# Re-planning a two-pass GCN kernel: 17 slots, a halved row-sum accumulator, high digits by half blocks, x kept in SBUF

**Trace summary.** How to read it: one execution, slowest core, us unless ns; L and a number is a source line. 1 busy time by engine, 2 the same in 40 slices (tenths; PEclk the granted TensorE clock), 3 DMA queues, 4 the chain that set the end, 5 groups by cost and what they waited for, 6 DMA issues and landing times.

```text
span 1006.9 us, 14719 instructions
## 1 busy us (share of the span) xinstructions
PE 887.7 (88%) x5964; PEld 812.1 (81%) x5964; DVE 566.6 (56%) x399; ACT 584.7 (58%) x915; POOL 183.2 (18%) x173
## 2 busy tenths in 40 slices
PE   1087789789899899899989999899989999999997
PEld 0087779789889889898988898789868888888885
DVE  4111331431412462444526768989978888888885
ACT  2865135035154356666877756564388777778774
POOL 4000000000000032351225543653210000000000
PEclk9999899899999998999999999899999999999999
DMA  9999899999999999999999999699979999999960
GB/s 350 405 397 405 345 388 403 373 412 406 410 386 417 419 405 404 420 420 419 389 416 410 410 407 406 259 344 363 374 304 404 393 394 391 370 390 399 374 272 31
DMA packets 55362, 379.62 MB, mean 377 GB/s; under 512 B 6384, under 2 KB 6512, under 8 KB 10624
## 3 DMA queue, kind: packets, MB, share of 16 engines
q1 hardware_dynamic: 52704, 370.24, 91.8%
q0 software_dynamic: 2592, 8.46, 2.2%
HBM read 374.47 MB, written 4.19 MB: 376 GB/s over the span
## 4 chain that ended last, share of the span: by engine, by line
PE 59%; DMA 25%; DVE 4%; issue 4%; ACT 4%; POOL 3%; SPq 1%; ACTq 0%; DVEq 0%; POOLq 0%
PE main_ps L875 26%; DMA block_sb<-rows_adj 13%; PE main_ps L902 10%; PE main_ps L908 10%; PE main_ps L904 10%; DMA block_sb<-adj 6%; DMA guest_sb<-adj 5%; DVE low_sb L794 2%; DVE acc_sb L731 1%; ACT high_sb L1008 1%; POOL dinv_sb L1087 1%; PE turn_ps L917 1%; PE z_ps L854 1%; ACT z_sb L989 1%; ACT block_sb L978 1%
## 5 line engine op out<-in xcount | busy, mean ns | idle before, releaser
L875 PE MATMUL main_ps<-z_sb,block_sb 128*128 128x129 f32 x3040 | 361.7, 280 | 16.0 <-DMA block_sb<-adj 12.1
L875 PEld LDWEIGHTS main_ps<-z_sb,block_sb 128*128 128x128 f32 x3040 | 355.8, 197 | 19.7 <-DMA block_sb<-adj 14.3
L978 ACT ACTIVATE block_sb<-block_sb 128x2048 f32<-128x2048 f32 (+3 forms) x102 | 141.2, 1386 | 199.1 <-DMA block_sb<-rows_adj 199.0
L794 DVE TENSOR_TENSOR low_sb<-block_sb,high_sb 128x2048 fp32r<-128x2048 f32 x94 | 218.6, 2335 | 41.1 <-ACT high_sb L1008 40.9
L902 PE MATMUL main_ps<-high_sb,zhi_sb 128*128 128x512 f32 x528 | 210.6, 399 | 2.2 <-ACT high_sb L1008 1.7
L904 PE MATMUL main_ps<-high_sb,zlo_sb 128*128 128x512 f32 x528 | 207.1, 392 | 0.0
L1008 ACT ACTIVATE high_sb<-block_sb 128x2048 fp32r<-128x2048 f32 x94 | 179.3, 1916 | 43.5 <-PE main_ps L908 32.9
L765 DVE TENSOR_TENSOR total_sb<-total_sb,main_ps 128x516 f32<-128x516 f32 (+1 forms) x80 | 55.0, 689 | 211.3 <-PE main_ps L875 211.2
L908 PE MATMUL main_ps<-low_sb,zhi_sb 128*128 128x512 f32 x528 | 142.9, 392 | 0.6 <-DVE low_sb L794 0.6
L875 PE MATMUL main_ps<-z_sb,guest_sb 128*128 128x129 f32 x928 | 118.7, 290 | 19.0 <-DMA guest_sb<-adj 19.0
L875 PEld LDWEIGHTS main_ps<-z_sb,guest_sb 128*128 128x128 f32 x928 | 115.5, 206 | 21.2 <-DMA guest_sb<-adj 20.9
(11 more groups left out here) (57 smaller groups left out, 575.1 us busy)
## 6 DMA issues: line engine op xcount, KB each, us to landing
block_sb<-adj SPq DMA_DIRECT2D x189, 1024.0 KB, 8.0
block_sb<-rows_adj SPq DMA_DIRECT2D x71, 1024.0 KB, 9.3
guest_sb<-adj SPq DMA_DIRECT2D x67, 1024.0 KB, 7.6
guest_sb<-rows_adj SPq DMA_DIRECT2D x22, 1024.0 KB, 8.8
x_sb<-x SPq DMA_DIRECT2D x16, 256.0 KB, 9.0
xres_sb<-x POOLq DMA_DIRECT2D x16, 256.0 KB, 6.7
out<-y_sb POOLq DMA_DIRECT2D x16, 256.0 KB, 6.9
wT_sb<-wT SPq DMA_DIRECT2D x1, 64.0 KB, 2.3
```

Of the source, the lines that this page charges most:

```text
L794: nc.vector.tensor_tensor(low_sb[slot_of[n]][:], slot_ap(slot_of[n]), high_sb[k % STAGES][:], ALU.subtract).then_inc(low_ready, 1)
L875: mm = nc.tensor.matmul(stat_tile(pair, c), tile[:, a, c * P:(c + 1) * P], z_sb[:, j, a], start=first and a == 0 and c % 2 == 0, stop=a == ...
L978: nc.scalar.activation(piece, piece, ACT.Copy, accum_out=pieces_sb[:, s, a, which:which + 1]).then_inc(pieces_done, 1)
```

**Starting point.**

| what | value |
|---|---|
| time, median of 3 runs | 1008.38 us (1007.57 to 1011.41) |
| the profiled execution: time, span | 1008.71 us, 1006.9 us |
| busy: PE, DVE, ACT, POOL | 88%, 56%, 58%, 18% |
| moved by DMA | 379.62 MB, mean 377 GB/s |
| loads of 1 MB: blocks of adj, row pieces | 189 + 67 = 256, 71 + 22 = 93 |
| chain that ended last | PE 59%, DMA 25%, DVE 4%, issue 4%, ACT 4%, POOL 3% |
| split products: L902 matmuls / 4 | 528 / 4 = 132 |
| split on VectorE (L794), mean | 2335 ns (block slots), 2312 ns (guest slots) |

**Task.**

```python
def reference(x, adj, L0_gnn_W, L0_gnn_b):      # x 8192x128, adj 8192x8192, W 128x128, all float32
    h = jnp.maximum(_layernorm(x, axis=-1), 0.0)
    A_hat = adj + jnp.eye(8192)
    d_inv_sqrt = A_hat.sum(axis=1) ** (-0.5)
    A_norm = d_inv_sqrt[:, None] * A_hat * d_inv_sqrt[None, :]
    return x + (A_norm @ h) @ L0_gnn_W.T + L0_gnn_b
```

**Change tried.** The tables are new, with 88 blocks left to the second pass. One of three stages for high digits goes and becomes a 17th slot for loads; the two left are used as four halves, so that ScalarE, VectorE and TensorE hand on half blocks. The row-sum accumulator is half a block wide, and each block is added to it in two halves. The residual's own load of x is dropped: x stays in its buffer (relu now writes h_sb), GpSimd adds the bias and multiplies by the square root of the row total, VectorE adds it to the strip's total, and the total is scaled at the end by ScalarE. hT_sb and the two taken_sb become one carry_sb. The transposes of h wait in the plan for a load in the middle of the strip. The planner's assumed durations change too.

```diff
-STAGES = 3
+HALVES = 4
+STAGES = HALVES // 2
...
-BANDS = [6, 3, 4, 2, 2, 3, 3, 1, 2, 0, 0, 1, 0, 0, 0, 0]
-
-AHEAD = [0, 19, 41, 30, 19, 0, 1, 1, 0, 0, 0, 0, 0, 0, 0, 0]
-
-LOWER_DIGITS = [0, 0, 0, 0, 0, 0, 0, 0, 0, 0, 1, 2, 2, 7, 4, 8]
-
-KEPT_DIGITS_FROM = 8
-
-DIGITS_FROM = 5
-DIRECT_FROM = 12
+BANDS = [6, 4, 3, 1, 3, 2, 3, 1, 3, 1, 1, 2, 1, 1, 0, 0]
+
+AHEAD = [0, 13, 31, 26, 31, 3, 5, 6, 1, 2, 4, 3, 0, 0, 0, 0]
+
+LOWER_DIGITS = [0, 0, 0, 0, 0, 0, 2, 0, 0, 4, 4, 1, 0, 4, 4, 8]
+
+KEPT_DIGITS_FROM = 10
+
+DIGITS_FROM = 4
+DIRECT_FROM = 13
 
 
 ONE_SET_FROM = 8
-LONG_FROM = 8
-KEPT_FIRST, AHEAD_FIRST, MIX = False, False, 0.9
+LONG_FROM = 7
+KEPT_FIRST, AHEAD_FIRST, MIX = True, False, 0.8
...
-STAGE_END = 7
-DIGIT_ENDS = [15, 13, 11, 9, 7, 5]
-SLOTS = 16
+STAGE_END = 6
+DIGIT_ENDS = [14, 12, 10, 8, 6, 4]
+DIGIT_PAIRS = [14, 12, 10, 8, 6, 4]
+SLOTS = 17
 STAGE_AT = SLOTS - STAGES - len(DIGIT_ENDS)
 SLOT_ENDS = [ALWAYS] * STAGE_AT + [STAGE_END] * STAGES + DIGIT_ENDS
...
-            add("ACT", ("ln1", s), 2.0, (s - 1, 5), ("x", s), *([("tz", s - 2)] if s >= 2 else []))
+            add("ACT", ("ln1", s), 2.0, (s - 1, 5), ("x", s))
             add("ACT", ("ln2", s), 2.4, (s - 1, 5), ("ln1", s), ("mean", s))
-            add("ACT", ("ln3", s), 2.0, (s - 1, 5), ("scale", s))
+            add("ACT", ("ln3", s), 2.0, (s - 1, 5), ("scale", s), *([("tz", s - 1)] if s else []))
+            add("POOL", ("biased", s), 2.2, (s, 6), ("ln3", s))
...
-            add("PE", ("tz", s), 0.7, (s, 0), ("ln3", s), *([("zsc", s - 1)] if s else []))
+            mine = [k for k, load in enumerate(self.loads) if self.window(k) == s and load[3] is False]
+            add("PE", ("tz", s), 0.5, (s, 0), ("ln3", s), ("load", mine[len(mine) // 2]),
+                *([("zsc", s - 1)] if s else []))
...
+            add("POOL", ("root", s), 0.5, (s, 5), ("dinv", s), ("biased", s))
+            add("POOL", ("unscaled", s), 2.2, (s, 5), ("root", s))
+            add("DVE", ("rest", s), 0.75, (s + 1, 2), ("unscaled", s))
...
-                self.add("POOL", ("rest1", i), 2.0, (i + 4, 8), *totals)
-                self.add("POOL", ("rest2", i), 2.2, (i + 4, 7), ("rest1", i))
-                self.add("POOL", ("rest3", i), 2.2, (i + 4, 6), ("rest2", i))
-                before = [("out", e - 2)] if e >= 2 else []
-                self.add("ACT", ("scaled", e), 1.45, (n, 1), ("turn", g), *before, *([("scaled", e - 1)] if e else []))
-                self.add("DVE", ("out", e), 0.8, (n, 0), ("scaled", e), ("rest3", i), *([("out", e - 1)] if e else []))
+                before = [("scaled", e - 2)] if e >= 2 else []
+                self.add("DVE", ("out", e), 0.72, (n, 0), ("turn", g), ("fold", n - 1), *totals, *before,
+                         *([("out", e - 1)] if e else []))
+                self.add("ACT", ("scaled", e), 1.3, (n, 1), ("out", e), *([("scaled", e - 1)] if e else []))
...
-        LOAD_US, X_US, ISSUE_US, LANDED_US, SIGNAL_US = 2.52, 0.75, 2.0, 1.0, 0.12
+        LOAD_US, X_US, ISSUE_US, LANDED_US, SIGNAL_US = 2.52, 0.75, 3.5, 1.0, 0.12
+
+        OVERLAP_US = {("hi", "lo"): 1.0, ("lo", "spl"): 1.6}
...
-                        user = ("spl", self.splits[len(self.splits) - STAGES])
-                    elif kind == "lo":
-                        if self.splits[low_count] != key[1]:
+                        user = ("lo", self.splits[len(self.splits) - STAGES])
+                        last = ("spl", user[1])
+                        if last not in self.began or user not in done:
                             continue
-                        user = pair_of(key[1])
+                        first = max(first, self.began[last] + 1.0, done[user] - 1.0)
+                        user = None
...
-        acc_sb = sb("acc_sb", [P, TILES * STRIP])
+        acc_sb = sb("acc_sb", [P, 2 * STRIP])
         fold_sb = sb("fold_sb", [P, STRIP])
         x_sb = sb("x_sb", [P, 2, TILES, D])
-        hT_sb = sb("hT_sb", [P, STRIP])
-        taken_sb = sb("taken_sb", [P, 2, STRIP])
-        xres_sb = sb("xres_sb", [P, TILES, D])
+        h_sb = sb("h_sb", [P, TILES, D])
+        carry_sb = sb("carry_sb", [P, STRIP])
...
-        high_sb = [nc.alloc_sbuf_tensor_at(f"high{k}_sb", [P, TILES, STRIP], F32R,
-                                           offset=block_at + (STAGE_AT + k) * slot_bytes) for k in range(STAGES)]
...
+        def wait_carry_used(engine, kind, n):
+
+            for reader, m in plan.carried[:plan.carried.index((kind, n))][-1:]:
+                if reader == "turn":
+                    engine.wait_ge(products_turned, turn_place[m])
+                else:
+                    engine.wait_ge(projected, m + 1)
 
...
-                        sp.wait_ge(h_turned, i - 1)
+                        sp.wait_ge(rest_done, rest_place[i - 2])
...
-                mine = sum_order[s]
-                if n == mine[0]:
-                    return
-                if n == mine[1]:
-                    held = slot_ap(slot_of[mine[0]]).rearrange("p a i -> p (a i)")
+                halves = tile.rearrange("p (h a) i -> p h (a i)", h=2)
+                if n == sum_order[s][0]:
                     if s > 0:
                         dve.wait_ge(folded, s)
+                    nc.vector.tensor_tensor(acc_sb[:], halves[:, 0], halves[:, 1], ALU.add).then_inc(sums_done, 1)
                 else:
-                    held = acc_sb[:]
-                    dve.wait_ge(sums_done, sum_place[n] - 1)
-                nc.vector.tensor_tensor(acc_sb[:], held, tile.rearrange("p a i -> p (a i)"),
-                                        ALU.add).then_inc(sums_done, 1)
+                    for h in range(2):
+                        dve.wait_ge(sums_done, sum_place[n] - 2 + h)
+                        nc.vector.tensor_tensor(acc_sb[:], acc_sb[:], halves[:, h], ALU.add).then_inc(sums_done, 1)
...
-                mine = sum_order[s]
-                if len(mine) > 1:
-                    summed = acc_sb[:]
-                    dve.wait_ge(sums_done, sum_place[mine[-1]])
-                else:
-                    summed = slot_ap(slot_of[mine[0]]).rearrange("p a i -> p (a i)")
-                    if s > 0:
-                        dve.wait_ge(folded, s)
-                nc.vector.tensor_tensor(acc_sb[:, 0:2 * STRIP], summed[:, 0:2 * STRIP], summed[:, 2 * STRIP:4 * STRIP],
-                                        ALU.add).then_inc(halves_done, 1)
-                dve.wait_ge(halves_done, s + 1)
+                dve.wait_ge(sums_done, sum_place[sum_order[s][-1]])
...
-                dve.wait_ge(high_ready, k + 1)
-                nc.vector.tensor_tensor(low_sb[slot_of[n]][:], slot_ap(slot_of[n]), high_sb[k % STAGES][:],
-                                        ALU.subtract).then_inc(low_ready, 1)
+                for h in range(2):
+                    dve.wait_ge(high_ready, 2 * k + h + 1)
+                    nc.vector.tensor_tensor(low_sb[slot_of[n]][:, 2 * h:2 * h + 2], slot_ap(slot_of[n])[:, 2 * h:2 * h + 2],
+                                            high_sb[(2 * k + h) % HALVES][:], ALU.subtract).then_inc(low_ready, 1)
...
-            def output(e):
-                dve.wait_ge(outputs_scaled, e + 1)
-                dve.wait_ge(rest_done, rest_place[strip_of_output[e]])
-                nc.vector.tensor_tensor(y_sb[:, e % 2], y_sb[:, e % 2], total_sb[:, strip_of_output[e], :, 0:D],
-                                        ALU.add).then_inc(outputs_done, 1)
+            def add_rest(s):
+                dve.wait_ge(x_unscaled, s + 1)
+                wait_total(dve, s, "rest", s)
+                held = total_sb[:, s, :, 0:D]
+                nc.vector.tensor_tensor(held, held, x_sb[:, s % 2], ALU.add).then_inc(rest_done, 1)
+
+            def sum_output(e):
+                dve.wait_ge(products_turned, turn_place[finals[e]])
+                wait_total(dve, strip_of_output[e])
+                if e == 0:
+                    dve.wait_ge(folded, NS)
+                if e >= 2:
+                    dve.wait_ge(stored[e % 2], 16 * (e // 2))
+                nc.vector.tensor_tensor(y_sb[:, e % 2], total_sb[:, strip_of_output[e], :, 0:D], turn_ps[:],
+                                        ALU.add).then_inc(outputs_summed, 1)
...
-                    mm = nc.tensor.transpose(z_ps[:, a], x_sb[:, s % 2, a], ident_sb[:])
+                    mm = nc.tensor.transpose(z_ps[:, a], h_sb[:, a], ident_sb[:])
...
-                pe.wait_ge(high_ready, k + 1)
+                for h in range(2):
+                    high = high_sb[(2 * k + h) % HALVES]
+                    pe.wait_ge(high_ready, 2 * k + h + 1)
+                    for a in range(2):
+                        nc.tensor.matmul(bank, zhi_sb[j][:, 2 * h + a], high[:, a],
+                                         start=first and h + a == 0, stop=False, skip_group_check=True)
+                        mm = nc.tensor.matmul(bank, zlo_sb[j][:, 2 * h + a], high[:, a],
```

(119 more changed lines are left out.)

60 lines of the change are left out of this document (16 added, 44 removed).

**Forecast.** Loads were taken to bound the first pass, TensorE's split products the second. 1008.4 - 13.6 (second loads) - 10 (x) - 3 (transposes) + 8 (exact products) = 990 us, range 973 to 1010.

**Outcome.** Run time went down by 3.9%.

The changed kernel took 969.55 us (median of 4 runs, 968.51 to 969.99) against 1007.98 us before: the ratio is 0.9612, 95% interval [0.9587, 0.9637]. That is 38.4 us less; 18 were forecast, and 973 to 1010 us was the range. In the profiled executions the span fell from 1006.9 to 966.1 us, by 40.8.

The account below looks back on a forecast made before the run.

Parts of the forecast that it names:

- Three terms of the sum: Savings forecast: 13.6 us from five fewer second loads, 10 us from x's separate loads, 3 us from the transposes.
- A loss of 8 us: First pass: extra exact products on TensorE partly show beside full loads, adding 8 us.
- The second pass: Second pass, paced by TensorE: five fewer second loads, each with a split product of 2.72 us, save 13.6 us.
- The separate loads of x: First pass: dropping 16 separate loads of x, 4.2 MB, saves some 10 us at 411 GB/s.
- The transposes: First pass: transposes set mid-strip save 3 us of the 40.2 us TensorE waited for the scaled z.
- some 25 us more work for TensorE in the first pass: First pass: 118 split products instead of 132 mean more exact ones; idle time absorbs about 25 us except 8.
- a DMA share of 1.00 at 411 GB/s: First pass, 300 to 400 us: loads are the bound, with TensorE at 93% beside them.

**Why the prediction was right in direction and too small in size.**

The kernel took 969.6 us where 990 were forecast. Three terms of the sum came within 3 us of what was measured. A loss of 8 us that was added did not show, and a gain of 12 us, the 17th slot, was missing; together these are about the 20 us by which the forecast was off.

**The second pass: right in size, in part by luck.** It was to lose five split products of 2.72 us, 13.6 us, one for each block that is no longer loaded a second time. From the last scaling of z to the end the kernel took 276.0 us before and 259.8 after, 16.2 less, and 94 split products in that stretch became 89.5. Their pace stayed 2.72 us although the copies of high digits were cut in halves. The prediction's mechanism is there, but the figure is what is left of two larger ones: with the old constants in the changed kernel 97 split products were left, so the new constants took 7.5 away and the rest of the change had added 3.

**The separate loads of x: right.** They were put at 10 us, their bytes at the rate of the loads. With these bytes put back alone, spread over GpSimd's queue, the kernel took 977.1 us, 7.5 more; the kernel before, with 15 of the 16 loads left out, took 1003.6, 4 less. "DMA: Bandwidth & Descriptors" of the Trainium skill (§ Issuing engines are not separate DMA queues) says that DMAs of all issuing engines run on the same 16 DMA engines and interleave. The trace agrees: up to the last scaling of z these extra bytes went at the unchanged rate, 402 GB/s against 401, and that point came 8.2 us later.

**The transposes: right in size, the mechanism not shown.** 3 us were forecast, out of TensorE's waits for the scaled z; with the transposes set early again the kernel took 972.8 us, 3.3 more. But between 80 and 500 us, where the kernel before waited 16.4 us for z, none of that wait came back; ahead of 80 us one of 21.7 us did, and other waits there shrank as much. So the size is right by luck as far as these runs tell.

**The step that failed: "beside full loads some of it will show; I count 8 us of loss".** 14 blocks moved from split to exact products, and the prediction counted some 25 us more work for TensorE in the first pass. None of it shows as a loss. Until the last scaling of z TensorE was idle for 109.3 us before and for 79.6 after, busy only 5 us more, and that point came 24.6 us earlier. Two things took the work up. TensorE had idle time beside the loads. And its blocks ran faster: an exact block took 3.84 us of busy time before and 3.73 after, at a mean granted clock of 0.97 and 0.99 up to that point, some 16 us over 138 blocks. The prediction itself said that the loads bound the first pass; then work on an engine that waits for loads is free until its idle time is used up, and the term should have been near zero. That limit was reached: from 500 us to the last scaling of z TensorE was busy 205.1 of 206 us. No run changed the number of exact products alone. With the old constants, which have 14 fewer of them but also another order, put back in the changed kernel, the first pass ended 5.2 us later, not sooner.

**The missing term: the 17th slot.** The sum had nothing for it. With 16 slots, and all else as changed, the kernel took 981.6 us, 12.0 more, all of it before the last scaling of z. The loads' mean rate up to there was 401 GB/s with 17 slots and 392 with 16, and 392 in the kernel before. The prediction took a DMA share of 1.00 at 411 GB/s for full loads. But from 200 to 400 us the loads ran at 405 GB/s in the kernel before and at 406 in the changed kernel with 16 slots, both at a share of 1.00, and at 417 with 17: there was rate left, and a buffer to be had for it. The slot is also not the dropped stage for high digits, as the section on the change has it: in both kernels the stages lie inside the slots. Its 8 KB a partition come from smaller tiles: the row-sum accumulator gives 4 KB, and h_sb and carry_sb take 4 KB less than hT_sb, the two taken_sb and xres_sb did. The dropped stage leaves a further slot to the loads once splitting has begun; what that is worth was not tried.

**The main cause.** The two largest single causes that were measured are the new constants and the 17th slot. With the old constants put back alone the kernel took 994.75 us, 25.2 more, and 22.2 us of the profiled difference came after the last scaling of z, where 97 split products of 2.72 us were left instead of 89.5. With the slot taken away again it took 12.0 us more, through the rate of the loads. By stages: the first pass, paced by its loads up to some 500 us and by TensorE from there, ends 24.6 us earlier, and the second pass, paced by TensorE's split products, is 16.2 us shorter. Up to the last scaling of z the slot was worth 12.5 us, x's bytes 8.2, the new constants 5.2 and the transposes 3.5. Each was measured alone in the changed kernel, and they need not add up. One gain is in none of them: from 55 to 200 us the loads ran at 387 GB/s before and at 415 to 418 in every run of the changed kernel, with 16 slots too, which is some 10 us of loading. Its cause stays open; the halved accumulator, the half blocks and the planner's new durations were not tried by themselves.

**What to carry to other kernels.**

Find which resource sets the pace of each stage, and charge a change only in that resource: in a stage paced by loads count bytes and buffers, in one paced by an engine count its steps; work for an engine that waits is free until its idle time is gone. And look again after the change, since the engine that had idle time may set the pace then, as TensorE did here from 500 us on. One more buffer can be worth more than the bytes saved, here 12 us against 8; a DMA share of 1.00 does not rule that out, so compare the rate with the best that the same loads reach (here 405 against 417 GB/s). When a cost is put back to measure it, look in the trace for what else the edit holds up.

**What the runs showed of the hardware that was not expected.**

- A DMA share of 1.00 was not the full rate: from 200 to 400 us the loads ran at 405 and 406 GB/s with 16 slots of 1 MB, at a share of 1.00, and at 417 with 17, at 1.01. Up to the last scaling of z, 401 against 392 GB/s went with 12.5 us, for the same work and nearly the same bytes.
- With its loads undisturbed one core took 420 GB/s from HBM (300 to 400 us of the kernel after). "DMA: Bandwidth & Descriptors" (§ Where 436 GB/s comes from) of the Trainium skill gives 435 GB/s for the fabric and some 358 GB/s as an HBM limit for a core (716 GB/s of a stack over two cores), and says that the HBM side binds. Here, with a program on one core, the measured rate is well above the second figure.
- GpSimd waiting 80.7 us in all for its own small loads, 5 us a strip, went with a kernel 15.8 us longer than the same loads with 7.7 us of such waits. The load queue runs in order: with the 80.7 us of waits, no load was issued from 608.6 to 619.1 us, 10.1 us of it a wait for x's buffer, and then x's load and four of 1 MB within 2 us. Its waits for that buffer grew from 31.2 to 44.7 us.
